# Two-layer transformer kernel, first stage: wide-head units inside the last narrow rank, last PV product and state copies moved

### What does this kernel compute?

```python
xn = layernorm(x)
x = x + attn8(xn) + experts(xn)               # wide heads: 8 x 64
xn = layernorm(x)
x = x + attn16(xn) + transformer6(xn)         # narrow heads: 16 x 8
def attn8(t):  return (softmax(causal(q @ k.T)) @ v * sigmoid(t @ w_gates)) @ wo
def experts(x):                               # comb: the weights of the top 4 experts, 0 elsewhere
    h = silu(x @ w1) * (x @ w3)
    return sum_e(comb[e] * h[e] @ w2[e]) + shared_expert(x)
def attn16(x): return softmax(causal(q @ k.T)) @ v @ Wo.T
```

### What does the change do?

Four edits, all in the first stage.

1. In the loop trips the last narrow rank is ordered anew. The first three wide steps (`as 0`, `at 0`, `as 1`) run inside it: `as 0` ahead of the rest of rank 2, `at 0` and `as 1` behind `bp 3 1`. `bt 3 2` comes ahead of `bp 3 1`, and `bo 2` and the rest of rank 3 follow; `bo 3` stands behind `as 2` instead of behind `as 1`.
2. The last wide PV product and its eviction (`ap 15`, `oc 3`) move from the end of the wide units to behind `cq 0`, ahead of `g 0` and `ab`.
3. `ya` waits for the gated attention output alone, issues the four products of its first tile with `wo`, and only then waits for the last gated expert chunk.
4. The two VectorE copies into `state` move from behind `bn 0` to behind the maxima of `bs 1 1`. The last trip has this too; the head trip has edits 2 and 3.

```diff
-    return out
+    return [key for key in out if key not in LAST_PV]
...
-def narrow_heads():
+def narrow_heads(units=()):
...
     for r in range(RANKS):
+        if units and r == LAST_RANK:
+            out += units[0:1] + rest_of(r - 1) + [("bt", r, 0), ("bt", r, 1), ("bp", r, 0), ("bt", r, 2), ("bp", r, 1)]
+            out += units[1:] + [("bo", r - 1)] + rest_of(r)
+            continue
...
+FIRST_UNITS = [("as", 0), ("at", 0), ("as", 1)]
+LAST_PV = [("ap", UNITS0 - 1), ("oc", PAIRS0 - 1)]
...
-EXPERT = ([("gs",), ("h3", 0), ("h1", 1), ("ag",), ("h3", 1), ("cq", 0), ("g", 0), ("ab",), ("h1", 2), ("g", 1),
+EXPERT = ([("gs",), ("h3", 0), ("h1", 1), ("ag",), ("h3", 1), ("cq", 0)] + LAST_PV + [("g", 0), ("ab",), ("h1", 2), ("g", 1),
...
-        + [("bs", 0, 2)] + PROJECTED[9:10] + [("bs", 0, 1)] + PROJECTED[7:8] + PROJECTED[10:] + narrow_heads()
-        + wide_heads({**SPLIT, **CLOSE, 0: rest_of(LAST_RANK) + [("rt", 5)], 1: [("bo", LAST_RANK), ("rt", 6)], 3: [("ot",)],
-                      5: [("y1",)]}) + EXPERT)
+        + [("bs", 0, 2)] + PROJECTED[9:10] + [("bs", 0, 1)] + PROJECTED[7:8] + PROJECTED[10:] + narrow_heads(FIRST_UNITS)
+        + [key for key in wide_heads({**SPLIT, **CLOSE, 0: [("rt", 5)], 1: [("rt", 6)], 2: [("bo", LAST_RANK)] + SPLIT[2], 3: [("ot",)],
+                                      5: [("y1",)]}) if key not in FIRST_UNITS] + EXPERT)
...
                     for p in range(PAIRS0):
                         nc.tensor.matmul(yt, oT[:, p, t * P:(t + 1) * P], wo[:, p, :], start=(p == 0), stop=False)
+                    if ready:
+                        ready()
+                        ready = None
...
-                    pe.wait_ge(gated.sem, gated.value(it, CH0))
                     settle(pe, passed)
                     ps, = take(it, key)
-                    ring.steps.done(output(ps, range(2)), key)
+
+                    def hidden_ready():
+                        pe.wait_ge(gated.sem, gated.value(it, CH0))
+                        settle(pe, passed)
+
+                    ring.steps.done(output(ps, range(2), hidden_ready), key)
...
-                elif kind == "bn":
-                    r = at[0]
-                    augmented.done(V.tensor_tensor(qz1[:, r, :], full(it, key)[:, :], qz1[:, r, :], ALU.add), key)
-                    if r == 0:
+                    if at == (1, 1):
                         copied.wait(dve, it, ("x1t",))
                         settle(dve, passed)
                         own = slice(s - 1, s)
                         V.tensor_copy(state[0:D // 2, own, 0:N].rearrange("p s n -> p (s n)"), x1T[0:D // 2, :])
                         V.tensor_copy(state[D // 2:D, own, 1:N + 1].rearrange("p s n -> p (s n)"), x1T[D // 2:D, :])
+                elif kind == "bn":
+                    r = at[0]
+                    augmented.done(V.tensor_tensor(qz1[:, r, :], full(it, key)[:, :], qz1[:, r, :], ALU.add), key)
```

More of the change, by code:

```diff
@@ L286 @@
 RANKS = 4
+LAST_RANK = RANKS - 1
 ACC = BANKS - 1
@@ L297 @@
 HEAD = [("gr",)] + projections() + [("rt", n) for n in range(EARLY)] + wide_heads({**SPLIT, **CLOSE}) + EXPERT
-LAST_RANK = RANKS - 1
 LAST = ([("ln",), ("x1t",), ("q1",), ("k1",), ("v1",)] + flat(scores_of(0)) + narrow_heads() + rest_of(LAST_RANK)
@@ L583, in product, with output @@
                 ring.steps.done(nc.tensor.matmul(ps[0:m, :], lhsT, rhs, start=True, stop=True), key)
-            def output(ps, tiles):
+            def output(ps, tiles, ready=None):
                 for t in tiles:
```

### What does the profiler show before the change?

How to read it: one execution, slowest core, us unless ns; L and a number is a source line. 1 busy time by engine, 2 the same in 40 slices (tenths; PEclk the granted TensorE clock), 3 DMA queues, 4 the chain that set the end, 5 groups by cost and what they waited for, 6 DMA issues and landing times. The chain is left out here.

```text
span 4588.7 us, 172736 instructions
## 1 busy us (share of the span) xinstructions
PE 4320.0 (94%) x68794; PEld 2568.1 (56%) x68794; DVE 3279.9 (71%) x5779; ACT 2763.2 (60%) x5481; POOL 2196.4 (48%) x1997
## 2 busy tenths in 40 slices
PE   7999999998699999999999999999999999999995
PEld 4555555455356555555556555565555655555553
DVE  4656666565478777877777777777787777777772
ACT  4544555455366666666666666666666666666663
POOL 0000000000367666666666766766666676676661
PEclk9999999999799999999999999999999999999997
DMA  1000000000121112211121112211122111221112
GB/s 39 8 6 8 8 4 8 6 8 3 35 58 48 49 50 62 53 49 49 47 68 49 49 46 61 57 49 50 45 60 59 49 49 43 68 53 47 48 45 65
DMA packets 145061, 189.72 MB, mean 41 GB/s; under 512 B 34151, under 2 KB 66298, under 8 KB 144250
## 3 DMA queue, kind: packets, MB, share of 16 engines
q1 hardware_dynamic: 144250, 178.39, 14.4%
HBM read 29.39 MB, written 4.19 MB: 7 GB/s over the span
## 5 line engine op out<-in xcount | busy, mean ns | idle before, releaser
L1355 POOL TENSOR_TENSOR cs<-cs 128x512 f32<-128x512 f32 x768 | 978.0, 1277 | 524.6 <-DVE cs L1678 520.6
L1479 PE MATMUL psum<-wqkv,xw 128*128 128x512 f32 x2304 | 1192.4, 609 | 34.8 <-DVE tiled L1619 26.3
L1678 DVE TENSOR_TENSOR cs<-psum,rots 128x1024 f32<-128x1024 f32 x768 | 934.0, 1221 | 226.8 <-PE psum L1479 214.7
L1364 POOL TENSOR_TENSOR qk<-cs,rn 128x512 f32<-128x512 f32 x768 | 777.4, 1044 | 328.4 <-ACT rn L1546 301.9
L1562 ACT ACTIVATE sq<-psum 128x512 f32<-128x512 f32 x768 | 459.1, 598 | 615.2 <-DVE cs L1678 571.1
L1390 POOL MEMSET qTl<- 128x2048 f32 x1 | 1.8, 1805 | 1197.5 <-POOLq L510 1197.5
L1632 DVE TENSOR_REDUCE ss<-sq 128x8 f32<-128x512 f32 x768 | 520.2, 677 | 7.0
L1426 PEld LDWEIGHTS psum<-pT,vw 64*64 64x64 f32 x18624 | 400.7, 135 | 186.0 <-issue 185.7
L1484 PEld LDWEIGHTS psum<-ident,qk 128*128 128x128 f32 x3088 | 356.3, 142 | 225.7 <-issue 164.3
L1479 PEld LDWEIGHTS psum<-wqkv,xw 128*128 128x128 f32 x2304 | 368.6, 190 | 199.8 <-issue 175.1
L1484 PE MATMUL psum<-ident,qk 128*128 128x128 f32 x3088 | 443.5, 278 | 21.2 <-POOL qk L1364 16.1
(11 more groups left out here) (207 smaller groups left out, 6762.1 us busy)
## 6 DMA issues: line engine op xcount, KB each, us to landing
vw<-vl SPq DMA_DIRECT2D x768, 128.0 KB, 2.4
vw<-vl SPq DMA_DIRECT2D x672, 64.0 KB, 2.0
wqkv<-in_wqkv SPq DMA_DIRECT2D x42, 256.0 KB, 4.0
wol<-in_wol SPq DMA_DIRECT2D x7, 512.0 KB, 4.1
w1l<-in_w1l SPq DMA_DIRECT2D x7, 341.0 KB
xin<-in_x SPq DMA_DIRECT2D x9, 256.0 KB, 2.8
xr<-in_x SPq DMA_DIRECT2D x8, 256.0 KB, 2.8
sums<-sumout SPq DMA_DIRECT2D x8, 256.0 KB, 2.3
```

The lines of the kernel that those rows point to most:

```text
L1355: summed_rot.done(nc.gpsimd.tensor_tensor(own, own, halves(cs[:, t % 2, j, 1, :])[:, :, ::-1, :], ALU.add), at)
L1364: rotated.done(nc.gpsimd.tensor_tensor(qk[:, j, :].rearrange("p (h c) -> p h c", c=EL), cs[:, t % 2, j, 0, :].rearrange("p (h c) -> p h c" ...
L1479: last = nc.tensor.matmul(ps[:, :], xw[:, t * P:(t + 1) * P], wqkv[:, col:col + BANK], start=True, stop=True)
L1678: parts.done(V.tensor_tensor(cs[:, t % 2, j, :, :].rearrange("p i (h c) -> p i h c", c=EL), twice, by_head, ALU.mult), at)
```

### How fast was the old version?

| | before |
|---|---|
| median of 3 runs | 4588.73 us |
| lowest, highest | 4584.69, 4589.64 us |
| the profiled execution's own time | 4590.51 us |
| its span in the profile | 4588.7 us |
| mean granted TensorE clock | 0.987 |
| TensorE matmul busy (PE) | 4320.0 us, 94% |
| VectorE busy (DVE) | 3279.9 us, 71% |
| ScalarE busy (ACT) | 2763.2 us, 60% |
| GpSimd busy (POOL) | 2196.4 us, 48% |

### Faster or slower?

| | before | after |
|---|---|---|
| median | 4588.73 us (5 runs, 4584.56 to 4590.41) | 4566.65 us (5 runs, 4561.91 to 4569.08) |
| profiled execution, its span | 4590.51, 4588.7 us | 4566.65, 4564.8 us |
| TensorE busy | 4320.0 us | 4319.8 us |
| start of the second stage (its first work on GpSimd) | 1216.8 us | 1190.2 us |
| second stage (span less that start) | 3371.9 us | 3374.6 us |

What follows compares the result with a forecast made beforehand. The prediction took TensorE to bound the first stage, with only its short waits to win. 4588.7 us less 7 (last narrow rank) and 10 (expert steps), nothing for the state copies, gave 4572 us, between 4562 and 4583 us.

Steps and rivals of the forecast that it cites:

- TensorE is the limit of the first stage, and only its waits can be won: First stage: no product is removed; only TensorE's short waits at narrow ranks and expert steps can close.
- Last narrow rank: Last narrow rank of seven loop trips: of 2.33 us of waits, net gain 1.0 us a trip, 7 us in all.
- the sentence that unit 0's exponentials: Last narrow rank: unit 0's exponentials precede rank 3's on ScalarE, so waits of 0.52 and 0.30 us grow some 0.5 together.
- Expert steps: Expert steps, eight trips: waits of 0.72 us ahead of `ab` and 0.82 us behind the last gated chunk filled; 10 us taken.
- the caution in the forecast: Expert steps: 1.5 us in each of eight trips is 12 us, of which 10 us was taken.
- The new wait that was feared: Gate products in the expert steps: they now wait for an eviction that ScalarE does behind four copies; might open a wait.
- State copies: Two copies of about 0.41 us on VectorE move from one place with slack to another: gain nothing.
- From trips to the kernel: Whole kernel: 7 us from the rank and 10 us from the expert steps off 4588.7 us give 4572 us.

### Why was the prediction right?

The change made the kernel 22 us faster, 4566.65 us against a forecast of 4572 us and a range of 4562 to 4583 us. The main cause is that short waits of TensorE, the limit of the first stage, were filled with work that was ready. A loop trip of the first stage went from 144.70 to 140.99 us. The four edits, each tried alone, shortened it by 1.62 us (last narrow rank), 1.05 us (last PV product), 0.95 us (products with `wo` ahead of the wait) and 0.33 us (state copies): 4.0 us for the 3.7 us that they gave together.

**TensorE is the limit of the first stage, and only its waits can be won: right.** Its busy time is unchanged, 4320.0 and 4319.8 us, while from 100 to 1000 us of the span it rose from 840 to 858 us: the same work, packed closer. The windows of the profile, before and after (us, then busy us and count of TensorE's matmuls, its weight loads, VectorE, ScalarE and GpSimd, granted clock, DMA share, GB/s):

```profile
100.00:1000.00 900.00, 840.00 (x6673) 478.69 (x6672) 546.13 (x1328) 462.75 (x1151) 0.00 (x0) 1.00 0.03 7
```
```profile
100.00:1000.00 900.00, 858.06 (x6864) 488.03 (x6862) 562.33 (x1365) 469.73 (x1169) 0.00 (x0) 1.00 0.03 7
```

**Last narrow rank, 1.0 us a trip: the filling was right, the size too small.** The step that was off is the sentence that unit 0's exponentials, ahead of those of rank 3 on ScalarE, would make two waits grow by some 0.5 us together. They went from 0.52 + 0.30 to 0.61 + 0.21 us, the same 0.82 us. With this edit alone the waits of the rank fell from 2.33 to 0.82 us and the trip by 1.62 us. ScalarE had the room, as its timeline shows. Before, it was idle for 1.06 us and 0.63 us between the end of one rank's exponentials and the start of the next:

```profile
610.60 1.64 ACT L892 ACTIVATE pb<-psum 128x384 f32<-128x384 f32 x4 [2.79 <-PE psum L765]
613.30 0.59 ACT L895 COPY oz<-psum 128x512 f32<-128x512 f32 x1 [1.06 <-PE psum L778]
614.51 3.60 ACT L892 ACTIVATE pb<-psum 128x512 f32<-128x512 f32 x8 [0.63 <-PE psum L765]
```

After, unit 0 stands in that time, and 0.36 us of it are still left:

```profile
599.99 0.37 ACT L870 ACTIVATE prob<-psum,negmax 128x128 f32<-128x128 f32 x1 [0.63 <-DVE negmax L1033]
...
600.69 0.58 ACT L908 COPY oz<-psum 128x512 f32<-128x512 f32 x1
601.63 3.60 ACT L905 ACTIVATE pb<-psum 128x512 f32<-128x512 f32 x8 [0.36 <-PE psum L778]
```

Rank 3's exponentials start 1.34 us after the start of their product in both kernels (after: 600.29 and 601.63 us; before: 614.51 us above, and TensorE's row below). The product ends the wait, not the queue ahead.

```profile
613.17 1.14 PE L755 MATMUL psum<-qz,kz 32*128 32x512 f32 x8
```

Two more kernels show that the whole order matters. With unit 0's scores left behind, the other steps in the rank, the trip took 144.08 us, against 143.08 us with them ahead. With those scores as the only wide step in the rank, it took 145.30 us and the kernel 10 us more than before, of which seven trips explain 4 us: the wait of 0.62 us closed, and the one behind the last transposed scores grew from 0.42 to 1.06 us, as nothing filled it any more.

**Expert steps, 1.5 us in each of eight trips, of which 10 us in all was taken: right, the size too small.** Alone, the PV product between the gate products gave 1.05 us a trip where 0.72 us of wait stood, and the `wo` products ahead of the wait gave 0.95 us for 0.82 us. In eight trips that is 16 us: 2 us of the difference is the caution in the forecast, 4 us that the edits gave more than the waits they filled, which stays open. The new wait that was feared, for an eviction that ScalarE does behind four copies, did not open.

**State copies, nothing: wrong, but small.** They did not stand in slack. They stood on VectorE ahead of the maximum that frees a PSUM bank for the next transposed scores; moved alone, they shortened TensorE's wait from 0.94 to 0.70 us and the trip by 0.33 us.

**From trips to the kernel: the total came closer than its terms, and that is luck.** By the edits tried alone the terms are 11.3 us for the rank, 16 us for the expert steps and 2.3 us for the copies, 30 us in all against a forecast of 17 us. Together they gave less: seven trips of 3.71 us are 26.0 us, and the head trip gave 1.6 us (the first copy into `state` moved from 139.67 to 148.95 us, but its new place in the trip is 10.88 us later), of which 0.4 us is no merit of the change: the first weights landed earlier, GpSimd's first use of them is at 18.18 in place of 18.55 us. The second stage began 26.6 us earlier, so 1 us was lost again behind the seventh trip. The second stage's own length in the eight profiles of this study, where nothing in it was changed, lies between 3366.2 and 3374.6 us; in the two compared it is 2.7 us longer after. So 22 us is what the medians show of some 26 us won in the first stage, and the interval of the ratio, 16 to 27 us, just holds both.

### What carries over to other kernels?

Where an engine waits for a chain of its neighbours in several short gaps, each gap wants a filler of its own. A filler taken from behind a gap opens that gap; here the reordering as a whole took 1.62 us off a trip, and one step of it without the others added 0.60 us.

Before charging a moved step's work on another engine to the critical path, look for that engine's idle time just there and at what ends it. Here a product ended it, the gaps were 1.06 and 0.63 us, and the exponentials put into them cost TensorE nothing.

In a ring of seven banks, a wait can hang on the reader of the product seven places back. Work that seems to stand in idle time (here two copies) costs when it stands in the queue ahead of that reader, 0.33 us a trip here.

### What did the runs show of the hardware?

The granted clock fell within a trip, in the same code that ran at full clock in the trips around it. In the kernel with the narrow rank alone changed one of the first six trips took 145.73 us, the others 143.01 to 143.27 us. Its windows of 4 us and TensorE's timeline there:

```profile
854.00:858.00 4.00, 3.06 (x27) 1.13 (x25) 3.67 (x7) 0.50 (x2) 0.00 (x0) 1.00 0.00 0
858.00:862.00 4.00, 2.97 (x19) 1.34 (x20) 1.75 (x5) 2.01 (x4) 0.00 (x0) 0.61 0.00 0
862.00:866.00 4.00, 4.00 (x32) 1.30 (x28) 0.46 (x1) 1.64 (x4) 0.00 (x0) 0.54 0.02 4
866.00:870.00 4.00, 3.78 (x52) 2.30 (x48) 2.59 (x9) 1.21 (x4) 0.00 (x0) 1.00 0.00 0
```
```profile
856.61 1.14 PE L761 MATMUL psum<-qz,kz 32*128 32x512 f32 x8 [0.94 <-DVE nm L1080]
...
858.69 1.56 PE L736 MATMUL psum<-kz,qz 32*128 32x384 f32 x8 [0.61 <-ACT pb L898]
...
861.21 1.66 PE L761 MATMUL psum<-qz,kz 32*128 32x384 f32 x8 [0.42 <-DVE nm L1080]
```

TensorE had waited 0.94 and 0.61 us within some three microseconds; then the clock stood near the lower of its two levels (1.2 of 2.4 GHz), eight products of 32x384 took 1.56 us in place of 0.93 us, and the trip lost 2.7 us. The kernel with the `wo` products alone moved (146.46 against 143.75 us) and the one with unit 0's scores alone ahead (148.00 against 145.30 us) had such a trip too, each behind the same waits. In the other trips of these kernels the same waits brought no fall. None of the three kernels has the state copies moved, and in the two profiles that have them moved (0.70 us in place of 0.94 us) the first six trips have none, but neither have those of three kernels without the move, the kernel before among them: too few to say that the shorter wait prevents it, and it was not tried.

Between the head trip and the first loop trip TensorE waits 2.05 us in all eight profiles. Behind it the granted clock from 120 to 124 us of the span was 0.61, 0.72 and 0.57 in three kernels (the last PV product moved alone, the `wo` products moved alone, the narrow rank reordered with unit 0's scores left behind) and 1.00 in the other five. From the first product behind the wait to the last `tT,wq` product took 11.0 to 11.1 us in the three and 9.39 us in the five, so one such fall cost 1.7 us. In the kernel with the last PV product moved alone, TensorE's row behind the wait and the window:

```profile
118.57 1.13 PE L589 MATMUL psum<-tT,wq 128*128 128x512 f32 x2 [2.05 <-ACTq L66]
```
```profile
120.00:124.00 4.00, 4.00 (x9) 1.73 (x7) 1.50 (x8) 2.06 (x5) 0.00 (x0) 0.61 0.23 67
```

The Trainium skill (TensorE: Matmul & The Clock Gate, section "Part 1: The HAM clock gate (the "warmup" mystery)") says that the lower clock is the default and that activity releases it. The trace agrees, 0.54 and then 1.00 once TensorE ran without a pause; that the clock can fall behind waits none of which is longer than 0.94 us, and behind the same waits mostly does not, is what these rows add.
